# Row sums from a column of ones in the value tiles, and normalisation in halves

## What was changed

In layers 1, 2 and 3 every head's values have one column more, set to 1.0 once, so that the product with the exponentials also gives their sum, as column 65 (or 17) of the head's part of the PSUM bank. The exponential no longer accumulates. The reciprocal now reads these columns from PSUM, after the products. In layers 1 and 2 the eight heads are spread over two banks of four (the second bank was allocated but unused there); the first four heads are normalised by VectorE at head 6 of the step, ahead of the low half of the keys in layer 2, the last four at the end. Layer 3 keeps one bank and one normalisation at the end. Layer 0 is unchanged.

```diff
--- before.py
+++ after.py
@@ -110,6 +110,7 @@
 
 
 LATE = [True, False, False, True]
+HALF_AT = 6
 WIDE = [(0, CT), (CT, CT), (2 * CT, CT)]
 LAYERS = [
     Layer(0, 64, C, WIDE,
@@ -144,11 +145,13 @@
 
 
     S = [sb(f"scores{p}", [T, UH, L.sw]) for p in range(2)]
-    V = [sb(f"values{p}", [CT, len(L.key_tiles), UH, L.d]) for p in range(2)]
+    wide = L.d if n == 0 else L.d + 1
+    V = [sb(f"values{p}", [CT, len(L.key_tiles), UH, wide]) for p in range(2)]
     PT = [sb(f"probsT{p}", [P, len(L.key_tiles) * T]) for p in range(2)]
     mx = [sb(f"rowmax{p}", [T, UH]) for p in range(2)]
     nb = [sb(f"expbias{p}", [T, UH]) for p in range(2)]
-    sums = [sb(f"sums{p}", [T, UH]) for p in range(2)]
+    if n == 0:
+        sums = [sb(f"sums{p}", [T, UH]) for p in range(2)]
     rec = sb("recip", [T, UH])
     On = sb("attn", [T, UH * L.d])
 
@@ -202,7 +205,11 @@
 
 
     ps = [ctx.enter_context(nc.psum_tensor(f"a{n}_ps{k}", [P, 512], F32)) for k in range(8)]
-    ac, aux, ptb, ob = ps[0:2], ps[2:5], ps[5:7], ps[7]
+    ac, aux, ptb, ob = ps[0:2], ps[2:5], ps[5:7], [ps[7]]
+    if n in (1, 2):
+        ob.append(aux[{1: 2, 2: 0}[n]])
+    OB = len(ob)
+    OH = UH // OB
 
 
     setup = nc.alloc_semaphore(f"a{n}_setup")
@@ -219,8 +226,8 @@
     pt_even = sig("pt_even", W_W, UH // 2)
     pt_odd = sig("pt_odd", W_W, UH // 2)
     pv_mm = sig("pv_mm", W_W, UH)
-    recd = sig("recd", W_W, 1)
-    normed = sig("normed", W_W, 1)
+    recd = sig("recd", W_W, OB)
+    normed = sig("normed", W_W, OB)
     count = {k: sum(s.count(k) for s in L.aux.values()) for k in AUX_WINDOW}
     aux_mm = {k: sig(f"{k}_mm", AUX_WINDOW[k], c) for k, c in count.items() if c}
     done = {k: sig(f"{k}_done", AUX_WINDOW[k], c) for k, c in count.items() if c}
@@ -453,8 +460,9 @@
                 pe.wait_ge(done["V"].sem, done["V"].at(u - 1))
                 if n == 1:
                     pe.wait_ge(vx_in[wpar], 16 * batch_of(j, par, -1) + 16)
-                pe.wait_ge(normed.sem, normed.at(u - 1))
-            out = ob[0:T, i * L.d:(i + 1) * L.d]
+            if i % OH == 0:
+                pe.wait_ge(normed.sem, normed.at(u - 1, i // OH))
+            out = ob[i // OH][0:T, i % OH * wide:(i % OH + 1) * wide]
             last = len(L.key_tiles) - 1
             for t, (c0, cn) in enumerate(L.key_tiles):
                 v = V[wpar][0:cn, t, i // 4 if n == 2 else i, :]
@@ -673,11 +681,28 @@
 
                 dve.wait_ge(aux_mm["T"].sem, aux_mm["T"].at(u))
             heads8 = lambda ap: ap.rearrange("p (h d) -> p h d", h=UH)
-            dve.tensor_tensor(heads8(On[:, :]), heads8(ob[0:T, 0:UH * L.d]), rec[:, :, None].to_broadcast([T, UH, L.d]),
+            dve.tensor_tensor(heads8(On[:, :]), heads8(ob[0][0:T, 0:UH * L.d]), rec[:, :, None].to_broadcast([T, UH, L.d]),
                               ALU.mult).then_inc(normed.sem, 1)
 
+        def normalise_summed(u, g):
+            h0, h1 = OH * g, OH * g + OH
+            both = ob[g][0:T, 0:OH * wide].rearrange("p (h d) -> p h d", h=OH)
+            dve.wait_ge(pv_mm.sem, pv_mm.at(u, h1 - 1))
+            dve.wait_ge(normed.sem, normed.at(u - 1, g))
+            dve.reciprocal(rec[:, h0:h1, None], both[:, :, L.d:wide]).then_inc(recd.sem, 1)
+            dve.wait_ge(recd.sem, recd.at(u, g))
+            if runs(W_O, u):
+
+                dve.wait_ge(aux_mm["T"].sem, aux_mm["T"].at(u))
+            dst = On[:, h0 * L.d:h1 * L.d].rearrange("p (h d) -> p h d", h=OH)
+            dve.tensor_tensor(dst, both[:, :, 0:L.d], rec[:, h0:h1, None].to_broadcast([T, OH, L.d]),
+                              ALU.mult).then_inc(normed.sem, 1)
+
         pieces = [(CT, 0, NCT * T)] if n != 1 else [(KEYS1, 0, T)]
 
+        if n != 0:
+            for p in range(2):
+                dve.memset(V[p][:, :, :, L.d:wide], 1.0)
         if n != 1:
             for p in range(2):
                 dve.memset(S[p][:, :, C:L.sw], 0.0)
@@ -736,6 +761,8 @@
                     if i % 2 == 0:
                         move_even(u, i)
                 evacuate_part(u, j, par, i, 1)
+                if OB == 2 and i == HALF_AT and runs(W_W, u):
+                    normalise_summed(u, 0)
                 if n in (1, 2) and runs(W_N, u):
                     for k in "QK":
                         if L.at[f"{k}_sum"] == i:
@@ -747,7 +774,10 @@
             if runs(W_A, u):
                 exp_bias(u, par)
             if runs(W_W, u):
-                normalise(u, par)
+                if n == 0:
+                    normalise(u, par)
+                else:
+                    normalise_summed(u, OB - 1)
 
         loop(dve, step)
 
@@ -760,10 +790,14 @@
             if i == 0:
                 act.wait_ge(biased.sem, biased.at(u - 1))
 
-                act.wait_ge(recd.sem, recd.at(u - 2))
+                if n == 0:
+                    act.wait_ge(recd.sem, recd.at(u - 2))
             s = S[wpar][:, i, 0:L.keys]
-            act.activation(s, s, ACT.Exp, bias=nb[wpar][:, i:i + 1], scale=1.0,
-                           accum_out=sums[wpar][:, i:i + 1]).then_inc(probs.sem, 1)
+            if n == 0:
+                act.activation(s, s, ACT.Exp, bias=nb[wpar][:, i:i + 1], scale=1.0,
+                               accum_out=sums[wpar][:, i:i + 1]).then_inc(probs.sem, 1)
+            else:
+                act.activation(s, s, ACT.Exp, bias=nb[wpar][:, i:i + 1], scale=1.0).then_inc(probs.sem, 1)
 
         def evacuate(u, j, par, m):
             k, i, bank = order[m]
@@ -813,7 +847,7 @@
                     dst = V[par][:, i, :, :]
                     sv = src[0:CT, :].rearrange("p (h d) -> p h d", h=UH)
                 elif n == 1:
-                    dst = V[par][0:T, 0, :, :]
+                    dst = V[par][0:T, 0, :, 0:L.d]
                     sv = src[0:T, :].rearrange("p (h d) -> p h d", h=UH)
                 if n < 2:
                     act.copy(dst, sv).then_inc(done["V"].sem, 1)
@@ -823,7 +857,7 @@
                     act.wait_ge(rsv_in, 16 * j + 16)
                     for t in range(NCT):
                         sv = src[0:CT, t * P:(t + 1) * P].rearrange("p (h d) -> p h d", h=nv)
-                        ins = act.activation(V[par][:, t, 0:nv, :], sv, ACT.Copy, scale=rsv[:, t:t + 1])
+                        ins = act.activation(V[par][:, t, 0:nv, 0:L.d], sv, ACT.Copy, scale=rsv[:, t:t + 1])
                     ins.then_inc(done["V"].sem, 1)
             if k == "T":
                 act.wait_ge(aux_mm["T"].sem, aux_mm["T"].at(u))
@@ -1008,7 +1042,7 @@
                 sp.wait_ge(setup, 1)
                 if n == 1:
                     for p in range(2):
-                        sp.dma_start(V[p][T + 1:KEYS1, 0, :, :], io["perv"][:, UH * p:UH * p + UH, :]).then_inc(extras, 16)
+                        sp.dma_start(V[p][T + 1:KEYS1, 0, :, 0:L.d], io["perv"][:, UH * p:UH * p + UH, :]).then_inc(extras, 16)
                     sp.dma_start(craw[:, :, 0:T], xT_src(0)).then_inc(batch_sem["ctxK_in"], 16)
                 if n != 1:
                     load_ctx(craw, ctx_src(0), batch_sem["ctxK_in"])
@@ -1030,7 +1064,7 @@
 
                 src = row(io["memv"], j)[par * 512:par * 512 + 512].rearrange("(o h d) -> o h d", o=1, h=UH)
                 sp.wait_ge(pv_mm.sem, pv_mm.at(u - 1))
-                sp.dma_start(V[par][T:T + 1, 0, :, :], src).then_inc(vx_in[par], 16)
+                sp.dma_start(V[par][T:T + 1, 0, :, 0:L.d], src).then_inc(vx_in[par], 16)
             if par == 1 and runs((0, UNITS - 1), u):
                 src = row(io["res"], j)
                 sp.wait_ge(done["W"].sem, done["W"].at(u - 1))
```

## What the kernel has to compute

```python
scores = jnp.einsum('bshd,bkhd->bhsk', q, k) * scale
attn = jax.nn.softmax(scores, axis=-1)
o = jnp.einsum('bhsk,bkhd->bshd', attn, v).reshape(B, S, D_MODEL)
out = o @ wo.T + bo
return xn + out
```

## Baseline

| what | value |
|---|---|
| time, median of 3 runs | 5927.83 us (5926.35 to 5934.06) |
| profiled execution | 5935.22 us, span 5933.3 us |
| busy over the span | PE 87%, PEld 80%, DVE 61%, ACT 62%, POOL 20% |
| layer 1, stretch 2700 to 3000 us | PE 263 us of 300, ACT 198, DVE 161 |
| layer 2, stretch 3700 to 4300 us | PE 566 us of 600, ACT 502, DVE 428 |
| layer 3, stretch 5200 to 5800 us | PE 558 us of 600, ACT 378, DVE 358 |
| reciprocal of 8 row sums | 0.20 us |
| normalising multiplication | 0.69 us for 512 columns, 0.29 us for 128 |
| matmul of probabilities and values | 253 ns at 64 columns, 233 ns at 16 |

### Profiler output for the unedited kernel

The page is one execution under the profiler, slowest core; times in us unless marked ns, Lnnn a source line. Parts: engine busy times, 40 slices in busy tenths (PEclk is TensorE's granted clock), DMA queues, the critical chain, the costliest instruction groups (busy, mean ns, idle before and its releaser), DMA issues. The chain is left out here.

```text
span 5933.3 us, 129684 instructions
## 1 busy us (share of the span) xinstructions
PE 5175.2 (87%) x38469; PEld 4724.8 (80%) x38469; DVE 3629.4 (61%) x10398; ACT 3678.6 (62%) x9987; POOL 1164.4 (20%) x836
## 2 busy tenths in 40 slices
PE   2889898999999787888887979999999898999999
PEld 1777787777778686777776868888888798888988
DVE  3666666666666564555555657777776665555565
ACT  3566656666666454666664468888888345666665
POOL 0333333333333100111110012222221000000000
PEclk9999999999999897999998989999999899999999
DMA  4333333333333311000001121111111111111111
GB/s 140 102 101 103 101 103 99 102 101 103 102 99 102 119 37 42 15 15 15 16 15 39 45 71 43 41 46 45 41 43 37 38 42 47 41 42 43 42 41 33
DMA packets 286032, 363.51 MB, mean 61 GB/s; under 512 B 93014, under 2 KB 269392, under 8 KB 285904
## 3 DMA queue, kind: packets, MB, share of 16 engines
q1 hardware_dynamic: 285904, 361.88, 21.2%
HBM read 234.25 MB, written 127.56 MB: 61 GB/s over the span
## 5 line engine op out<-in xcount | busy, mean ns | idle before, releaser
L461 PE MATMUL a_ps<-a_values,a_probsT 121*100 121x64 f32 (+2 forms) x10240 | 1208.9, 247 | 202.0 <-ACT a_probsT L879 109.7
L461 PEld LDWEIGHTS a_ps<-a_values,a_probsT 121*100 121x100 f32 (+1 forms) x10240 | 1092.4, 168 | 329.7 <-ACT a_probsT L879 149.1
L765 ACT ACTIVATE a_scores<-a_scores,a_expbias 100x361 f32<-100x361 f32 (+1 forms) x2048 | 1118.1, 548 | 229.5 <-DVE a_recip L669 100.4
L446 PE MATMUL a_ps<-w_ident,a_scores 100*121 100x100 f32 (+1 forms) x5120 | 871.6, 268 | 30.9 <-ACT a_scores L765 29.1
L446 PEld LDWEIGHTS a_ps<-w_ident,a_scores 100*121 100x121 f32 (+1 forms) x5120 | 774.1, 185 | 85.3 <-ACT a_scores L765 63.7
L642 DVE CUSTOM_DVE_ANT_0 a_scores<-a_ps,a_mask 100x361 f32<-100x361 f32 x1024 | 544.9, 532 | 323.6 <-PE a_ps L430 200.1
L941 POOL TENSOR_TENSOR a_src_lo<-a_src,a_src_hi 128x724 fp32r<-128x724 f32 (+1 forms) x128 | 192.0, 1500 | 2182.4 <-ACT a_src_hi L873 2182.3
L879 ACT COPY a_probsT<-a_ps 121x300 f32<-121x300 f32 (+1 forms) x1024 | 375.6, 367 | 349.6 <-PE a_ps L446 340.9
L926 POOL TENSOR_TENSOR a_scores<-a_scores,w_cmask 100x1444 f32<-100x1444 f32 x128 | 386.8, 3022 | 1009.6 <-DMA a_scores<-relpos_skew 1002.1
L663 DVE COPY a_probsT<-a_ps 121x300 f32<-121x300 f32 (+1 forms) x1024 | 423.4, 413 | 194.6 <-PE a_ps L446 191.6
L642 DVE CUSTOM_DVE_ANT_0 a_scores<-a_ps,a_scores 100x361 f32<-100x361 f32 x512 | 272.0, 531 | 372.8 <-POOL a_scores L926 188.0
(11 more groups left out here) (251 smaller groups left out, 12637.0 us busy)
## 6 DMA issues: line engine op xcount, KB each, us to landing
relpos_skew<-a_relpos SPq DMA_DIRECT2D x128, 718.8 KB
a_scores<-relpos_skew SPq DMA_DIRECT2D x128, 564.1 KB
a_src<-in_ctxT SPq DMA_DIRECT2D x96, 361.0 KB, 3.2
a_ctx_v<-in_ctxT SPq DMA_DIRECT2D x64, 361.0 KB, 3.1
attn_out<-a_yout SPq DMA_DIRECT2D x96, 100.0 KB
f_y<-attn_out SPq DMA_DIRECT2D x24, 400.0 KB
x_normT<-f_zT SPq DMA_DIRECT2D x48, 200.0 KB, 3.4
a_queriesT<-x_normT SPq DMA_DIRECT2D x96, 100.0 KB, 2.1
```

The costliest lines, as they stand in the source:

```text
L446: mm = pe.transpose(ptb[i % 2][0:cn, t * T:(t + 1) * T], S[wpar][:, i, c0:c0 + cn], W["ident"][0:T, 0:T])
L461: mm = pe.matmul(out, PT[i % 2][0:cn, t * T:(t + 1) * T], v, start=(t == 0), stop=(t == last))
L765: act.activation(s, s, ACT.Exp, bias=nb[wpar][:, i:i + 1], scale=1.0, accum_out=sums[wpar][:, i:i + 1]).then_inc(probs.sem, 1)
```

## Forecast, written ahead of the run

TensorE was taken to bound all three layers, ScalarE mattering only where TensorE waits for it. Gains of 12 + 22 + 0 us and a few for waits that shorten together made about 38 us, so 5890 us, range 5862 to 5922.

## Timing with the edit

The kernel now needs 0.8% more time.

The changed kernel took 5978.23 us (median of 4 runs, 5972.16 to 5989.48), the kernel before 5930.94 us on the same chip (5926.35 to 5939.14): ratio 1.008, 95% interval 1.006 to 1.0101. It is slower by 47 us, where 38 us less had been forecast.

A forecast was written before the change was run, and what follows sets the result against it.

The forecast's parts named there:

- the net gain for layer 2: Layer 2, TensorE's waits for ScalarE: 0.6 us a unit or more could go, less late keys; net 0.35 us, 22 us.
- Layer 1: Layer 1, TensorE's wait for the move of an odd head: one read less gives 0.19 us a unit, 12 us.
- Layer 3: Layer 3, TensorE's wait for VectorE's move of head 0: no read in that chain, reciprocal meets slack; at most 5 us.
- The added column: TensorE's matmul: costs next to nothing; 64 against 16 columns differ by 20 ns, which the weight load hides.
- The rival in the prediction: Normalisation delays layer 2's keys (35 us), reciprocal delays layer 3 (13 us), reads give 12 us: about 5964 us; slower 0.08.

## Looking back

### Why the prediction was wrong

The prediction was 5890 us (5862 to 5922), faster with a chance of 0.80. Measured were 5978.23 us against 5930.94 us before, slower by 0.8%. Layer 2 (first to last scores) was forecast to fall by 22 us and rose by 66.0 us, from 1121.1 to 1187.1 us.

**The main cause** is an order of starts between VectorE and GpSimd. In layer 2 VectorE's normalisation of the first four heads stands ahead of two subtractions for the low half of the next keys. In every second step GpSimd subtracts too (1.85 us). Before, the second of VectorE's subtractions began 0.26 us ahead of GpSimd's and took 0.53 us; after, it began 0.27 us behind it and took 1.97 us, in 31 of 64 steps against 1 before. TensorE waits for these keys: it stood still 1.36 us, and behind that its granted clock fell to 0.57 over the next 3.9 us, in which 16 matmuls for the queries took 3.45 us instead of 1.93 us. That is 1.36 + 1.52 = 2.9 us for each collision, or an estimated 89 us for 31 of them. With the normalisation placed behind the keys, everything else as in the changed kernel, the time was 5891.64 us, 87 us less, and layer 2 took 1095.8 us, 91.3 us less; with GpSimd's subtraction cut to a few columns and the order left as it was, 5892.41 us.

**The step that failed** is the net gain for layer 2. The prediction saw that the normalisation stands ahead of the keys and that these end only 0.16 us before TensorE loads for its next scores, and weighed this as a delay of 0.55 us less what ScalarE's earlier casts give back, a net gain of 0.35 us a step. It took VectorE's durations as fixed, 0.53 us for the second subtraction wherever it starts, and asked nothing about GpSimd. The size of the delay was not the matter: with GpSimd out of the way the late keys cost TensorE no wait at all, and layer 2 took 1096.0 us. What the delay did was to let GpSimd start first. The sign of it stood in the kernel before: the bias of the exponential took 1.04 us under GpSimd's subtraction and 0.17 us in other steps.

**ScalarE's gain helped to set the trap.** Neither the place of the normalisation nor the removal of the reads did harm without the other. In the kernel before VectorE ended its move of head 6 at 4016.45 and stood idle 0.37 us until ScalarE's casts of the keys were done; the first subtraction began at 4016.82. That slack would have taken most of the 0.6 us. GpSimd's subtraction starts when ScalarE's cast of the next context, right behind the casts of the keys, is done (4016.74 + 0.80, then GpSimd at 4017.62). So as long as VectorE waits for the casts, ScalarE sets both starts, and VectorE stays ahead. Without the reads ScalarE reaches its casts earlier against VectorE, and the slack is nearly gone: over layer 2 VectorE waits for them 29.3 us before and, with the normalisation behind the keys, 6.4 us. With the early half put in and the reads kept, the second subtraction began 0.03 us ahead of GpSimd's, one of 64 was held, and the kernel took 5929.52 us, as before (ratio 0.9994, interval 0.9985 to 1.0004).

**What was right, and how far.** With the first four heads normalised behind the keys the kernel is 40 us below the kernel before (5931.72), and with the order left and GpSimd's subtraction cut 39 us (5892.41), against a forecast sum of 38 us. The layers are from single executions of the kernels without reads: the changed one, the one with the normalisation behind the keys, and the one with GpSimd's subtraction cut.

- Layer 1: 12 us were forecast; it fell by 15.2, 15.7 and 8.7 us (from 870.4 to 855.2, 854.7 and 861.7 us). The path was not the one forecast. The prediction took the gain from TensorE's wait for the move of an odd head, 0.19 us a unit less; in the stretch 2400 to 3000 us this wait is 34.1 us before and 33.5 us after, in 44 and some 45 units, 0.03 us a unit less. The number was met in part by luck, and where layer 1's gain comes from stays open.
- Layer 2 without the collision: 22 us were forecast, it fell by 25 us (1121.1 to 1095.8 and 1096.0). TensorE's waits for ScalarE went from 23.9 to 2.2 us in the stretch 3800 to 4300 us with the normalisation behind the keys, as forecast. But the 22 us were 0.6 us a unit less a price for the late keys; that price was nothing, so the 0.6 was too high: 25 us are 0.4 us a unit. Two errors partly cancelled.
- Layer 3: nothing to 5 us was forecast, it fell by 8.4, 6.6 and 3.2 us (998.2 to 989.8, 991.6 and 995.0), so the later reciprocal did no harm that shows.

The added column cost nothing that shows: the matmul of probabilities and values took 253 ns at 64 and at 65 columns in layer 2, 233 and 234 ns at 16 and 17 in layer 3.

**The rival in the prediction** (the first half's normalisation delays the keys by its full length, and the late reciprocal layer 3) gave 5964 us, 14 us from the measured time, but by luck: its mechanism did not act, as neither the delay by itself nor the reciprocal cost anything that shows.

**What the Trainium skill says of it.** Its page "SBUF — State Buffer", section "Who interferes with whom", says that a VectorE instruction with two SBUF inputs contends with a GpSimd instruction that reads SBUF, that the ports the two engines share are an exclusive lock, and that the order of issue decides who blocks. This case's traces agree: two-input subtractions from SBUF were held (1.97 for 0.53 us) where GpSimd was first and lengthened GpSimd's operation (1.33 for 0.95 us) where VectorE was; the normalising multiplication, with one input from PSUM, ran at 0.42 us beside GpSimd. The same section lists `tensor_scalar` among the operations that can take the shared ports, when their operands meet conditions given on another page; the bias, a `tensor_scalar` at 1.04 for 0.17 us, agrees.

**What stays open.** Why TensorE's granted clock fell behind waits of 1.36 us, no run tells; that it did, and did not without them, the runs show. The reads' 38 us (5929.5 with them and 5891.6 without, which also moves the half in layer 2 and adds the halves in layer 1) were not divided by a run between the reads and the halves in layer 1.

### What to carry to other kernels

Before an operation is put ahead of another on VectorE, look at what GpSimd does at that moment: here, in the steps in which GpSimd's full subtraction ran, VectorE's subtraction with both inputs in SBUF took 0.53 us when it started first and 1.97 us when it did not, and a margin of some tenths of a us is used up by 0.6 us of new work. Place new work behind what TensorE needs next; the same work there, reading PSUM, ran beside GpSimd for nothing. A faster engine also moves the start of the ones that it feeds: here ScalarE, relieved of 1536 reads, took away the slack that would have hidden the delay, so two changes that were each harmless without the other cost 87 us together (5978.2 against 5891.6 us). Time them together and apart, and with the new work in either place.

### What the runs showed of the hardware that was not expected

- TensorE's granted clock fell behind a standstill of only 1.36 us: 1.00 over the 14 us before, 0.57 over the 3.9 us that follow, 1.00 again behind it; over the stretch 3700 to 4300 us it was 0.95, and 1.00 in the kernel with the normalisation behind the keys, which has no such standstill there. This doubled the price of each collision (1.36 us of waiting, 1.52 us of slower matmuls).
- A held operation is recorded as one long operation and counts as busy: in layer 2 VectorE is busy for 832 us after and for 795 us with the normalisation behind the keys, for the same operations, and no wait of VectorE shows. It is found by comparing the means of one line: 1277 ns for the second subtraction in the stretch 3800 to 4300 us after, 530 ns before, for one shape.

```profile
L569 DVE TENSOR_TENSOR a_kstack<-a_keys,a_kstack 64x361 fp32r<-64x361 f32 x27 | 34.5, 1277 | 0.4
L568 DVE TENSOR_TENSOR a_kstack<-a_keys,a_kstack 64x361 fp32r<-64x361 f32 x27 | 14.3, 530 | 0.8
```

These are the two subtractions in the groups of VectorE after, same stretch (busy, mean ns of one, idle before).
